# Conditioning merged into the selective scan: later weight loads, gate matmuls in the first chunk, Silu groups and small sums moved

### What does this kernel compute?

```python
ada = silu(c) @ ada_w.T + ada_b              # ada_w: 1536 x 1024
shift, scale, gate = split(ada, 3, axis=1)
xn = layernorm(x, ln_g, ln_b) * (1 + scale) + shift
x_in, z = split(xn @ in_proj_w.T, 2)         # DI = 1024 each
u = silu(causal_conv4(x_in) + conv_b)
dt_r, B, C = split(u @ x_proj_w.T, [64, 80])
dt = softplus(dt_r @ dt_proj_w.T + dt_proj_b)
h[t] = h[t-1] * exp(dt * A) + (dt * u) * B   # N = 16 states per channel
y = sum_n(h * C) + u * D_param
x = x + gate * ((y * silu(z)) @ out_proj_w.T)
# three attention layers follow; each also has a projection of silu(c)
```

### What was edited?

`stage_condition` and the barrier behind it are gone. In `stage_mamba` the sync queue now loads c, x, the shift and scale part of the conditioning weight (4 MB, into the memory that later holds B and C), the u weights, the gate part (2 MB, into the memory that later holds z), and the z weights. TensorE transposes the first half of x, projects shift and scale, and transposes the rest. The gate's 16 matmul calls are spread over groups 3 to 10 of chunk 0, VectorE adds the gate's bias at group 13. The tables change for all chunks: the norm's statistics and their use are one group later (23, 24, 27), the additions of the residual one group later, the Silus of z are done at groups 22, 29 and 33 (before 22, 28 and 38), those of u at 46, 53 and 58 (before 44, 52 and 58).

```diff
--- before.py
+++ after.py
@@ -172,58 +172,6 @@
     dve.wait_ge(f.folded, 3)
-def stage_condition(nc, a, keep):
...
-        ada_w = r.sb("ada_w", [P, KC, 3 * D])
...
-            film_load(sp, film, a)
...
-            nc.scalar.activation(silu[:, :, :], cond[:, :, :], ACT.Silu).then_inc(silu_done, 1)
...
-            film_pe(nc, pe, film)
...
-                    mm = nc.tensor.matmul(ps_gate[b][:, :], silu[:, k, b:b + 1].to_broadcast([P, P]),
...
-                                          ada_w[:, k, 2 * D:3 * D], start=(k == 0), stop=(k == KC - 1))
...
-            film_dve(nc, dve, film)
...
-                nc.vector.tensor_tensor(keep["gate"][:, b, :], ps_gate[b][:, :], gate_b[:, :], ALU.add)
...
-            make_identity(pool, keep["ident"], ident_done)
...
-
-
 def stage_mamba(nc, a, keep, bc_dram, out):
@@ -246,13 +194,15 @@
         XP_AT = {54 + n: n for n in range(4)}
         DT0 = 59
         DT_AT, READ, SOFT_AT, ADD_AT = 2, 2, 5, 4
-        STATS, RSTD, NORM = 22, 23, 26
-        OUT_READ = [6, 7, 11, 15]
+        STATS, RSTD, NORM = 23, 24, 27
+        OUT_READ = [7, 8, 12, 16]
         Z_COPY = [14 + 2 * e + 3 for e in range(CT)]
-        Z_SILU = {22: (0, 1, 2), 28: (3, 4, 5), 38: (6, 7)}
+        Z_SILU = {22: (0, 1, 2), 29: (3, 4, 5), 33: (6, 7)}
         TAP = [i + 3 for i, (e, half) in IN_AT.items() if half]
-        U_SILU = {TAP[2] + 3: (0, 1, 2), TAP[5] + 3: (3, 4, 5), TAP[7] + 3: (6, 7)}
+        U_SILU = {TAP[2] + 5: (0, 1, 2), TAP[5] + 4: (3, 4, 5), TAP[7] + 3: (6, 7)}
         GATE = {24: 0, 25: 1, 28: 2, 35: 3, 43: 4, 51: 5, 59: 6}
+        CG_AT = {3 + n: divmod(n, KC // 2) for n in range(NB * KC // 2)}
+        CG_READ = 13
         GATE_LAST = 2
         ws = [r.sb(f"w{i}", [P, KD * DI]) for i in range(2)]
@@ -291,10 +241,17 @@
         da = [r.ps(f"da{i}", [P, CH]) for i in range(DA_BANKS)]
         du = r.ps("du", [P, CH])
         ident, gate, neg_half = keep["ident"], keep["gate"], keep["neg_half"]
+        cond = r.sb("cond", [P, KC, NB])
+        film_w = bc[:, 0:4, :, :].rearrange("p g r t -> p (g r t)").rearrange("p (k n) -> p k n", k=KC)
+        gate_w = zy
+        gate_b = u[:, U_SLOTS - 1, :]
+        silu = keep["silu"]
+        film = Film(r, keep, 0, film_w, da)
         fa, fb = keep["film"][:, 0, 0], keep["film"][:, 0, 1]
         names = ("weights_in x_loaded var_done rstd_done x_normed work_full dt_full dt_read soft_done dt_done du_done "
                  "drive_done exp_done scan_done state_saved hc_done sum_done y_read gated z_done tap_done tap_added u_done "
-                 "xp_read bc_written out_gated residual_in stored own_act own_norm setup_done zero_done")
+                 "xp_read bc_written out_gated residual_in stored own_act own_norm setup_done zero_done "
+                 "cond_in small_in gate_w_in silu_done ident_done neg_done")
         s = {n: r.sem(n) for n in names.split()}
         work_free = [r.sem(f"work_free{i}") for i in range(2)]
         w_in = [r.sem(f"w_in{i}") for i in range(2)]
@@ -308,7 +265,7 @@
             return [("tr", n, k) for k in range(KD)] + [("in", n, e) for e in range(CT)] + [("xp", n, 0)]
-        order, weights = before_scan(0), [("in", 0), ("z", 0)]
+        order, weights = before_scan(0) + [("cg", 0, b) for b in range(NB)], [("in", 0), ("z", 0)]
         for it in range(NCH):
             order += [("z", it, e) for e in range(CT)]
             order += before_scan(it + 1) if it + 1 < NCH else []
@@ -378,8 +335,12 @@
                     sp.dma_start(bc[:, g, :, :].rearrange("p r t -> p (r t)"),
                                  row_on_all(bc_dram[g * 2 * G * CH:(g + 1) * 2 * G * CH])).then_inc(bc_in[g], 16)
+            ada_w = a["ada_w_T"].rearrange("(k p) n -> p k n", p=P)
+            sp.dma_start(cond[:, :, :], a["cond_T"].rearrange("(k p) b -> p k b", p=P)).then_inc(s["cond_in"], 16)
             load_x(0)
+            sp.dma_start(film_w, ada_w[:, :, 0:2 * D]).then_inc(film.loaded, 16)
             load_weights("in", 0)
+            sp.dma_start(gate_w[:, :, :], ada_w[:, :, 2 * D:3 * D]).then_inc(s["gate_w_in"], 16)
             load_weights("z", 0)
             spread_bc(0)
             for it in range(NCH):
@@ -433,6 +394,9 @@
                 pool.wait_ge(s["z_done"], n + 1)
                 nc.gpsimd.tensor_tensor(zy[:, ct, :], u_at(it, ct), zy[:, ct, :], ALU.mult).then_inc(s["gated"], 1)
+            make_identity(pool, ident, s["ident_done"])
+            nc.gpsimd.memset(neg_half[:, :], -0.5).then_inc(s["neg_done"], 1)
+            pool.wait_ge(s["neg_done"], 1)
             make_rstd(0)
             for e in range(CT):
                 for j in reversed(range(TAPS)):
@@ -471,9 +435,14 @@
         @block.scalar
         def _(act):
+            act.dma_start(keep["cols"][:, :], a["columns"]).then_inc(s["small_in"], 16)
             act.dma_start(w_x[:, :, :], a["x_proj_w_T"].rearrange("(k p) n -> p k n", p=P)).then_inc(s["weights_in"], 16)
             act.dma_start(w_dt[:, :], a["dt_proj_w_T"]).then_inc(s["weights_in"], 16)
+            act.dma_start(gate_b, row_on_all(a["L0_cond_ada_b"][2 * D:3 * D])).then_inc(s["small_in"], 16)
+            act.wait_ge(s["cond_in"], 16)
+            nc.scalar.activation(silu[:, :, :], cond[:, :, :], ACT.Silu).then_inc(s["silu_done"], 1)
             act.preload_act_table_set("natural_log_exp_and_others")
+            act.wait_ge(s["small_in"], 32)
             nc.scalar.activation(a_neg[:, :, :], a_log, ACT.Exp).then_inc(s["setup_done"], 1)
             act.wait_ge(s["setup_done"], 1)
             nc.scalar.activation(a_neg[:, :, :], a_neg[:, :, :], ACT.Copy, scale=-1.0).then_inc(s["setup_done"], 1)
@@ -569,6 +538,7 @@
             for t in range(TT):
                 normalise(0, t)
+            act.wait_ge(film.folded, 3)
             for k in range(KD):
                 turn(0, k)
             for e in range(CT):
@@ -672,6 +642,8 @@
             def add_residual(it, t):
+                if it == 0 and t == 0:
+                    wait_freed(dve, "cg", 0, NB - 1)
                 bank = wait_full(dve, "out", it, t)
                 nc.vector.tensor_tensor(bank[:, :], bank[:, :], gate[:, it // NC_B, :], ALU.mult).then_inc(s["out_gated"], 1)
                 dve.wait_ge(s["out_gated"], it * TT + t + 1)
@@ -681,6 +653,8 @@
             nc.vector.memset(zeros[:, :], 0.0).then_inc(s["zero_done"], 1)
             norm_stats(0, 0)
             norm_stats(0, 1)
+            dve.wait_ge(s["small_in"], 32)
+            film_dve(nc, dve, film)
             dve.wait_ge(s["zero_done"], 1)
             drive(0)
             for it in range(NCH):
@@ -696,6 +670,10 @@
                         read_y(it, ct - 1)
                     if it and i == READ:
                         read_y(it - 1, CT - 1)
+                    if it == 0 and i == CG_READ:
+                        for b in range(NB):
+                            bank = wait_full(dve, "cg", 0, b)
+                            nc.vector.tensor_tensor(gate[:, b, :], bank[:, :], gate_b, ALU.add).then_inc(freed("cg", 0, b), 1)
                     if it and i in OUT_READ:
                         add_residual(it - 1, OUT_READ.index(i))
                     if more:
@@ -795,7 +773,24 @@
                                           start=(g == 0 and j == 0), stop=(g == NG - 1 and j == G - 1))
                 mm.then_inc(s["sum_done"], 1)
-            for k in range(KD):
+            def project_gate(b, part):
+
+                if b == 0 and part == 0:
+                    pe.wait_ge(s["gate_w_in"], 16)
+                if part == 0:
+                    begin("cg", 0, b)
+                for k in range(2 * part, 2 * part + 2):
+                    mm = nc.tensor.matmul(at("cg", 0, b)[:, :], silu[:, k, b:b + 1].to_broadcast([P, P]), gate_w[:, k, :],
+                                          start=(k == 0), stop=(k == KC - 1))
+                if 2 * part + 2 == KC:
+                    mm.then_inc(s["work_full"], 1)
+
+            pe.wait_ge(s["ident_done"], 2)
+            for k in range(2):
+                transpose_x(0, k)
+            pe.wait_ge(s["silu_done"], 1)
+            film_pe(nc, pe, film)
+            for k in range(2, KD):
                 transpose_x(0, k)
             for e in range(CT):
                 project_u(0, e, 0)
@@ -811,6 +806,8 @@
                     sum_states(it * CG + i)
                     if g == DT_AT and ct + 1 < CT:
                         project_dt(it, ct + 1)
+                    if it == 0 and i in CG_AT:
+                        project_gate(*CG_AT[i])
                     if it and i in BACK_LATE:
                         project_back(it - 1, *BACK_LATE[i])
                     if i in Z_AT:
@@ -1823,7 +1820,6 @@
         x1, x2, x3 = (dram(f"x_after_L{i}", [NB * S, D]) for i in range(3))
         qk_parts = dram("qk_parts", [2, 2, D, NB * S])
         mask_parts = dram("mask_parts", [2, NB * S])
-        stage_condition(nc, a, keep)
```

(20 more changed lines are left out.)

### Where does the old version spend its time?

One profiled execution on the slowest core, in us unless ns is written; L12 is line 12 of the kernel. 1 busy time (PEld: TensorE's weight loads), 2 busy tenths in 40 slices (PEclk: granted clock), 3 DMA queues, 4 the chain that ended last, 5 costly groups with the idle time before them and its releaser, 6 DMA issues. The chain is left out here.

```text
span 6151.1 us, 61931 instructions
## 1 busy us (share of the span) xinstructions
PE 5427.8 (88%) x20064; PEld 2536.5 (41%) x20064; DVE 4143.5 (67%) x5409; ACT 2898.9 (47%) x5408; POOL 2942.1 (48%) x1520
## 2 busy tenths in 40 slices
PE   5888888888888869989999999999988888879797
PEld 2333333333333324434444444444434354544545
DVE  2998989899898962247777777777734444445353
ACT  3657575665757523315556555655651121212121
POOL 3778686877768641106666666666660000000000
PEclk8999999999999999979999999999998999989899
DMA  4020212112021123220110111111103202020101
GB/s 158 21 91 26 96 64 74 72 45 96 21 96 78 39 96 110 103 79 22 32 32 23 32 29 25 32 30 24 32 11 127 83 0 74 15 97 24 65 24 48
DMA packets 115660, 345.79 MB, mean 56 GB/s; under 512 B 12256, under 2 KB 13504, under 8 KB 100992
## 3 DMA queue, kind: packets, MB, share of 16 engines
q1 hardware_dynamic: 95392, 286.07, 14.1%
q0 software_dynamic: 9216, 33.56, 1.4%
q10 hardware_dynamic: 10784, 22.89, 1.0%
HBM read 274.29 MB, written 67.67 MB: 56 GB/s over the span
## 5 line engine op out<-in xcount | busy, mean ns | idle before, releaser
L1344 DVE TENSOR_REDUCE attn_mx<-attn_ps_max 128x1 f32<-128x512 f32 x2048 | 1270.6, 683 | 440.7 <-PE attn_ps_max L1216 436.3
L1199 POOL TENSOR_TENSOR attn_pair_sum<-attn_prob 128x1024 f32<-128x1024 f32 x512 | 1208.5, 2382 | 672.2 <-ACT attn_prob L1310 672.2
L451 POOL TENSOR_TENSOR mamba_hc<-mamba_h,mamba_bc 128x1024 f32<-128x1024 f32 x512 | 1219.2, 2383 | 475.9 <-DVE mamba_h L663 427.1
L794 PE MATMUL mamba_y<-mamba_hc,ident 128*128 128x512 f32 x2048 | 1045.7, 635 | 354.2 <-POOL mamba_hc L451 353.0
L1310 ACT ACTIVATE attn_prob<-attn_ps_s 128x512 f32<-128x512 f32 x2048 | 1061.1, 604 | 624.8 <-PE attn_ps_s L1241 621.3
L551 ACT ACTIVATE mamba_da<-mamba_dt,mamba_a_neg 128x512 f32<-128x512 f32 x1024 | 701.2, 689 | 751.9 <-DVE mamba_h L663 748.0
L663 DVE TENSOR_TENSOR_SCAN mamba_h<-mamba_da,mamba_state,mamba_h 128x512 f32<-128x512 f32 x768 | 939.8, 1265 | 0.0
L1241 PE MATMUL attn_ps_s<-attn_q_stack,attn_k_stack 100*128 100x512 f32 x2048 | 862.1, 424 | 11.5 <-DMA attn_q_stack<-attn_m_parts 5.6
L1216 PE MATMUL attn_ps_max<-attn_k_stack,attn_q_stack 98*128 98x512 f32 x2048 | 836.2, 415 | 16.7 <-DMA attn_q_stack<-qk_parts 15.9
L794 PEld LDWEIGHTS mamba_y<-mamba_hc,ident 128*128 128x128 f32 x2048 | 374.5, 197 | 957.8 <-POOL mamba_hc L451 514.2
L653 DVE TENSOR_TENSOR mamba_h<-mamba_du,mamba_bc 128x1024 f32<-128x1024 f32 x512 | 619.4, 1210 | 122.9 <-ACT mamba_state L557 103.0
(11 more groups left out here) (223 smaller groups left out, 6031.7 us busy)
## 6 DMA issues: line engine op xcount, KB each, us to landing
mamba_bc<-bc_dram SPq DMA_DIRECT2D x64, 1024.0 KB, 9.2
mamba_w<-in_in_proj_w_T SPq DMA_DIRECT2D x16, 2048.0 KB, 8.1
qk_parts<-qkv_pair POOLq DMA_DIRECT2D x64, 512.0 KB
attn_k_stack<-qk_parts SPq DMA_DIRECT2D x96, 256.0 KB
attn_q_stack<-qk_parts SPq DMA_DIRECT2D x96, 256.0 KB
mamba_x_in<-in_x SPq DMA_DIRECT2D x16, 1024.0 KB, 5.5
mamba_w<-in_out_proj_w_T SPq DMA_DIRECT2D x8, 2048.0 KB, 9.4
lin_norm_x<-x_after_L SPq DMA_DIRECT2D x16, 1024.0 KB, 5.7
```

Of the source, the lines that this page charges most:

```text
L451: nc.gpsimd.tensor_tensor(hc[:, gs % HC_SLOTS, :, :], h[:, gs % H_SLOTS, :, :], bc[:, g, G:2 * G, :], ALU.mult).then_inc(s["hc_done"], 1)
L794: mm = nc.tensor.matmul(y[ct % 2][:, :], ident[:, :], hc[:, gs % HC_SLOTS, j, :], start=(g == 0 and j == 0), stop=(g == NG - 1 and j == G ...
L1199: nc.gpsimd.tensor_tensor(pair_sum[p % 2][:, at], prob[2 * p % SLOTS][:, at], prob[(2 * p + 1) % SLOTS][:, at], ALU.add).then_inc(s["sum_d ...
L1344: nc.vector.tensor_reduce(mx[hd % 3][:, qt, kc:kc + 1], ps_max[seq % BANKS][:, :], AX.X, ALU.max).then_inc(s["bank_read"], 1)
```

### What were the times without the change?

| what | value |
|---|---|
| time, median of 3 runs | 6150.81 us (6150.29 to 6152.14) |
| the profiled execution's own time | 6152.75 us |
| its span in the trace | 6151.1 us |
| PE busy | 5427.8 us (88%) |
| VectorE (DVE) busy | 4143.5 us (67%) |
| ScalarE (ACT) busy | 2898.9 us (47%) |
| GpSimd (POOL) busy | 2942.1 us (48%) |
| mean granted TensorE clock | 0.957 |

### What did the forecast say?

One chain of waits bounds the time up to the first scan, then VectorE. Earlier u matmuls 29.4 us, plus 2 for warm TensorE, minus 1.3 for gate additions, moved Silus about zero: about 30 us, giving 6121 us, range 6106 to 6136.

### Faster or slower?

New time over old: 0.9966, so close to no change.

The kernel after the change takes 6129.32 us (median of 7 runs, 6126.82 to 6132.22) against 6150.81 us before (7 runs beside it). The ratio is 0.9966, 95% interval 0.9954 to 0.9978: 0.34% faster. The forecast was 6121 us, range 6106 to 6136.

A forecast was written before the change was run, and what follows sets the result against it.

The forecast's parts named there:

- the chain ahead of the first scan: Waits before chunk 0's first scan: said to set the time until there and to shorten by 31.4 us.
- the gate's additions: Two additions on VectorE, now in group 13 of chunk 0: said to still cost 1.29 us there.
- The start of the u matmuls: Ahead of the first scan: u matmuls said to begin near 44.5 us instead of 73.89, 29.4 us earlier.
- The gate's matmuls: 14.00 us, said to leave the chain and fit beside chunk 0's sums, 0.44 us each, four to a group.
- TensorE kept warm: At the start of the u matmuls: 16 us of work just before, instead of long idling, may give 1 to 2 us.
- The moved Silus: Scan stage, over 7 chunks: new Silu places said to sum to about zero, give or take 2 us a chunk.
- The Silus of u from group 44 to 46: Group 44, where taps met a Silu group and VectorE waited 4.96 us: the move eases that by 1 to 2 us.
- The Silus of z from 28 to 29 and from 38 to 33: Group 29 joins softplus and Silu, group 33 transposed reads and Silu: 2 us more waiting each.
- The empty group 38: Group 38 of a chunk, left without its Silus of z: said to ease VectorE's waiting by about 2 us.

### Why was the prediction right, with three terms off and two left out?

**Main cause.** The gain comes from the chain ahead of the first scan: the first scan of chunk 0 starts at 103.2 us instead of 131.9. With the merge alone, all Silus and small sums at their old places, the kernel took 6120.1 us against 6151.0 (31 us less); with the moved Silus and sums alone it took 6156.1 us (5 us more, at the edge of the noise). The forecast named this chain and gave it 31.4 us, less 1.3 us for the gate's additions. It gave 28.7 us up to the first drive, VectorE's product that feeds the first scans; 23.5 us were left at the last drive, and the whole change took 21.5 us off the time, 8 us less than forecast.

**The start of the u matmuls.** The forecast said that the shift and scale matmuls would still begin at 22 us, because as many bytes must land before them, end near 41 us, and let u begin near 44.5 us, 29.4 us earlier. They began at 21.3 us, were folded at 39.7 us, and u began at 43.5 us, 30.4 us earlier. That step was right.

**The gate's matmuls.** They were said to leave the chain (14.0 us before) and to fit beside the sums of chunk 0. With them put back ahead of u the first drive came 13.5 us later, but 2.0 us of that came from weights that landed later in that execution. Counted from the folding of shift and scale into the norm's factors, the matmuls are 11.5 us of the chain. So two fifths of the 28.7 us are theirs. The rest is not shown by a run of its own: by subtraction it comes from x being loaded, normalised and half transposed while the weights arrive, with no barrier between. In whole times the matmuls put back cost 7 us (6136.5 against 6129.3 and 6129.6), less than the trace has. In chunk 0 they cost nothing that the waits of VectorE show: it waits for nothing in groups 3 to 10. With the merge alone that chunk took 261.14 us against 259.49 before, of which 1.3 us are the two additions, as forecast.

**The failed step: TensorE kept warm, 1 to 2 us.** The forecast let the u matmuls profit from the 16 us of work just before them, against a long idle time before the change. They hardly did. TensorE was at full granted clock (1.00, the 2.4 GHz level) from 30 to 37 us, but from 37.5 to 43 us it was busy for only 2.79 us of 5.5, and from 40 to 46 us, into the first u matmuls, the granted clock was 0.50, the 1.2 GHz level; from 48.5 to 55 us it was 1.00. The first u bank, the eight matmuls of one channel tile, took 5.27 us. Before the change it took 5.70 us, at a mean of 0.65, with 3.95 us of transposes ahead of it. That is a gain of 0.4 us. With the gate's matmuls directly ahead of u the clock was 1.00 and the bank took 3.64 us. Further on, the projection of B, C and dt took 9.97 us instead of 8.49 at a mean clock of 0.71 instead of 0.83, and the wait for B and C was 0.5 us longer. The term was 2 us of gain, and between the start of u and the first drive came 1.7 us of loss (30.4 - 28.7). Why the clock was lower in that projection is not shown: TensorE was idle for 6.4 us ahead of it in both kernels. The projection after the change, then before it:

```profile
81.75 9.97 PE L738 MATMUL mamba_work<-mamba_u,mamba_w_x 128*96 128x512 f32 x16 [6.41 <-ACT mamba_u L485]
```

```profile
112.61 8.49 PE L760 MATMUL mamba_work<-mamba_u,mamba_w_x 128*96 128x512 f32 x16 [6.42 <-ACT mamba_u L516]
```

**The moved Silus, about zero.** The sum was nearly right in the traces (+0.3 us a chunk, 267.91 against 267.62 us, over chunks 1 to 6; 3.5 us over all eight against the merge alone). In whole times the moves cost 9 us (6129.3 and 6129.6 against 6120.1). That the sum lay near zero is luck: it is the difference of two large parts, which the forecast had too small, and two terms that it left out:

- The Silus of u from group 44 to 46. The forecast said 1 to 2 us a chunk. Together with the next group of them, from 52 to 53, and with nothing else of the tables moved, they shortened a chunk from 267.6 to 264.0 us, 3.6 us, and taken back alone they lengthened it by 3.3 us (271.2 against 267.9). A set of taps (3.1 us of ScalarE) and a Silu group (1.28 us of table load on each side of 1.67 us of Silu) no longer come back to back, so ScalarE catches up in between (how it does so is argued from the traces; the size is shown by the two runs). The wait of 4.96 us, and the 1.5 us that followed it, became 0.56, 0.97, 0.34 and 0.5 us, 4.3 us less. The step from 52 to 53, which the forecast did not price, goes the other way: a wait of 4.32 us became 0.56 and 4.62 us. No run moved one without the other.
- The Silus of z from 28 to 29 and from 38 to 33. The forecast said 2 us more at each of 29 and 33. The waits went from 1.28 + 0.68 to 4.3 us, and from none to 2.1 us: right.
- The empty group 38 was to give 2 us back. It gave nothing: the wait of 1.66 us there, which the profile puts down to GpSimd's product and not to ScalarE, is in both kernels unchanged.
- Left out: the statistics, moved from group 22 to 23, had covered the Silu group at 22. Without them VectorE waits 1.52 us there in every chunk. The trace before shows it in its last chunk, which has no statistics: a wait of 1.52 us at just that place (line below).
- Left out: one of the residual's sums and the first half of the statistics stand no longer directly ahead of the product dt*u, which took 1.8 and 1.9 us in these two places of a chunk and now takes 0.68. That gives 2.1 us a chunk back over the eight products. So the move of the statistics nearly pays for itself, 1.5 us of waiting against 1.2. (These two are read from the traces; no run moved the small sums or the statistics alone.)

In sum: -3.5 from u, +2.3 + 2.1 + 1.5 from z and the statistics, -2.1 from the products, which is +0.3. With the merge and only the Silus of u moved the kernel took 6099.3 us, 30 us less than the change as made; with everything but those, 6153.5 us, no less than before it.

The last chunk before the change, without statistics:

```profile
2089.15 1.23 DVE L653 TENSOR_TENSOR mamba_h<-mamba_du,mamba_bc 128x1024 f32<-128x1024 f32 x1 [1.52 <-ACT mamba_state L557]
```

The product dt*u after one of the residual sums; VectorE, then GpSimd, with the merge alone (old places):

```profile
390.92 0.69 DVE L651 TENSOR_TENSOR mamba_x_in<-mamba_work,mamba_x_in 128x512 f32<-128x512 f32 x1
391.53 1.81 DVE L616 TENSOR_TENSOR mamba_du<-mamba_dt,mamba_u 128x512 f32<-128x512 f32 x1
```

```profile
390.43 2.35 POOL L415 TENSOR_TENSOR mamba_hc<-mamba_h,mamba_bc 128x1024 f32<-128x1024 f32 x1 [1.07 <-DVE mamba_h L633]
```

and after the change, where the residual's sum comes later:

```profile
389.53 0.69 DVE L616 TENSOR_TENSOR mamba_du<-mamba_dt,mamba_u 128x512 f32<-128x512 f32 x1
...
393.76 0.67 DVE L648 TENSOR_TENSOR mamba_work<-mamba_work,gate 128x512 f32<-128x512 f32 x1
```

```profile
389.76 2.65 POOL L415 TENSOR_TENSOR mamba_hc<-mamba_h,mamba_bc 128x1024 f32<-128x1024 f32 x1 [1.06 <-DVE mamba_h L633]
```

In the old place dt*u starts 1.1 us into GpSimd's product, and ends 0.55 us after it, 1.81 us long; in the new place it starts 0.2 us ahead of GpSimd's product, takes 0.69 us, and it is GpSimd's that gets longer (2.65 instead of 2.35 us). The Trainium skill, in "SBUF — State Buffer", section "SBUF: two separate sides", says that VectorE and GpSimd share a pair of ports. Of an operation of VectorE with two SBUF inputs and one of GpSimd that reads SBUF, the first to start keeps the pair for its whole length, and the other blocks. The traces agree: dt and u both lie in SBUF, as do both inputs of GpSimd's product, while the product on line 623, whose first input lies in PSUM, took 1.21 us at 395.08 us with a GpSimd product under way.

On the table loads, the Trainium skill, in "ScalarE: Activation LUTs", section "Table sets: the hidden batching unit", advises to batch activations by set and gives about 2.7 us for a load. Here each of the 114 loads took 1.28 us, and in the second chunk before the change the Silus began 0.01 us behind one; the measured figure is the one to go by. The runs add that the number of loads does not decide alone: all kernels here have the same 12 loads in a chunk, and the places of the Silus, the statistics and the residual's sums made 7.3 us a chunk of difference (264.0 to 271.2 us).

**What stays open.** The changed kernel measured 6129.3 and 6129.6 us, the one without the moved groups 6120.1 us, although their last drives lie only 2.5 us apart. The ranges of their runs do not meet (6124.0 to 6134.2 against 6119.0 to 6123.2 us), so there is a difference. But the two traced executions took 6126.8 us, the fastest of seven, and 6123.2 us, the slowest of five, and from the last drive to the end all traces took 3913.8 to 3922.9 us in code that is the same in all. So single traces can't show where the other 7 us lie.

### What carries over to other kernels?

Work that only a later stage needs (here the gate's 14 us of matmuls and the barrier) is worth most of its length (here 11.5 us of the chain for the matmuls, in the traces) when it is taken out of the chain ahead of the first step of the engine that sets the pace, and the load and norm of x and half of its transposes cost nothing beside the weights' arrival. Where one engine feeds another through a few buffers, put two long pieces of its side work some steps apart, and judge each move of such a table by itself: here the moves of u's Silus won 3.5 us a chunk and the others lost 3.8, and together they looked like nothing. With the Silus of u at their new groups and the rest of the tables left as it was, the kernel took 6099.3 us, 30 us less than the change as made. A small operation on the pacing engine may be covering another's delay, or pushing a product with two SBUF inputs behind one of GpSimd.

### What did the runs show of the hardware?

After 16 us of dense work that ended at a granted clock of 1.00 came 5.5 us in which TensorE was busy for 2.79 us; the granted clock was 0.50 from 40 to 46 us, in the later part of that stretch and the first of the dense matmuls behind it, and 1.00 from 48.5 to 55 us. With 16 us of gate matmuls ahead of the same u matmuls it was 1.00, and the first u bank took 3.64 instead of 5.27 us. The product of two SBUF operands on VectorE took 0.68 us alone and 1.81 us when it started behind a GpSimd product. Each table load of ScalarE took 1.28 us.
